# Expert tiles: gate and up with standing weights copied per tile into four fixed buffers, tokens moving, and no transposes of the gated rows

## The edit

Gate and up now have the weights standing and the transposed rows moving: three blocks of 128 weight columns each for gate and up, so that the gated rows come out already transposed and go into the down product as they are. `tr`, its PSUM bank and ACT's copy `hmT` are gone, and the order of parts loses one step. The standing weights are read at a fixed place: SP copies the 768 gate and up columns of the tile's expert (128 x 768 f32) from `WA` or `WB` into one of four buffers `wide`, one DMA a tile, with an own read of the table. That copy for tile t-4 is issued just ahead of the rows of tile t, and those of the last four tiles behind the loop.

```diff
@@ -177,7 +178,7 @@
 FOLDS = 2 * E1
 TABLE = ([], [], ["cnt", "y", "big", "nt", "end", "ge", "e", "pst", "start", "dc", "dcl", "pc", "cs", "cn", "ec",
                   "er", "off", "rw", "rwi", "nv", "mb"])
-TILE = [["th"], ["g", "u"], ["tr"], ["y"], ["ht"], ["ge"], ["hc"], ["hid"], ["yv", "ix"]]
+TILE = [["th"], ["g", "u"], ["y"], ["ht"], ["ge"], ["hid"], ["yv", "ix"]]
 
 
 def a0_names():
@@ -323,8 +324,8 @@
             out += merged(*[chunks[step - k][k] for k in range(depth) if 0 <= step - k < B])
         if f < len(FFNS):
             out.append(("table", f, 0, ""))
-            for i in range(-1, NTILES[f] + 2):
-                for ahead, part in ((1, "th"), (0, "gu"), (-1, "tr"), (-2, "y")):
+            for i in range(-1, NTILES[f] + 1):
+                for ahead, part in ((1, "th"), (0, "gu"), (-1, "y")):
                     if 0 <= i + ahead < NTILES[f]:
                         out.append(("tile", f, i + ahead, part))
     return out
@@ -403,12 +404,12 @@
         hT = shared("hT", [P, 2, P])
         ge = shared("ge", [P, 2, F1])
         hm = shared("hm", [P, 2, F1])
-        hmT = shared("hmT", [P, 2, F1])
         yv = shared("yv", [P, SENT, P])
         tab = shared("tab", [P, 8, NT_MAX])
         tabe = shared("tabe", [P, 8, E0])
         bias = nc.alloc_sbuf_tensor_at("bias", [P, SLOTS, BIAS], BF16, offset=mt_at)
         got = nc.alloc_sbuf_tensor_at("got", [P, SLOTS, ROW], F32, offset=mt_at + 2 * SLOTS * BIAS)
+        wide = nc.alloc_sbuf_tensor_at("wide", [P, WSLOTS, 2 * F1], F32, offset=mt_at + 2 * SLOTS * BIAS + 4 * SLOTS * ROW)
         bsplit = nc.alloc_sbuf_tensor_at("bsplit", [P, 3, BIAS], BF16, offset=rows_at)
 
         def small(name, rows=P):
@@ -629,7 +631,21 @@
                 sp.wait_ge(table_steps[2].sem, table_steps[2].value(f, "rwi"))
                 for i in range(2):
                     sp.wait_ge(s_rows[i], 16 * 2 * TILES * (B // 2) * (f + 1))
+                def wide_of(t):
+                    g = TILE0[f] + t
+                    e = sp.value_load(tabi[0:1, 0, t:t + 1], min_val=0, max_val=EXPERTS[layer] - 1)
+                    if g == 0:
+                        sp.wait_ge(fold_steps[1].sem, fold_steps[1].value(FOLDS - 1, "fc"))
+                    if f == 2 and t == 0:
+                        sp.wait_ge(s_w2, 16)
+                    if g >= WSLOTS:
+                        sp.wait_ge(on["u"].sem, on["u"].value(g - WSLOTS, "u"))
+                    src = expert_weights(layer)[:, bass.ds(e * (2 * WIDE[layer]), 2 * F1)]
+                    sp.dma_start(wide[:, g % WSLOTS, :], src).then_inc(s_wide[g % WSLOTS], 16)
+
                 for t in range(NTILES[f]):
+                    if t >= WSLOTS:
+                        wide_of(t - WSLOTS)
                     g = TILE0[f] + t
                     slot = g % SLOTS
                     at = sp.value_load(tabi[0:1, 1, t:t + 1], min_val=0, max_val=E1 * REGION - P)
@@ -640,6 +656,8 @@
                         e = sp.value_load(tabi[0:1, 0, t:t + 1], min_val=0, max_val=E1 - 1)
                         sp.dma_start(bias[0:3, slot, :], bias_d[bass.ds(e, 1), :, :].rearrange("e k n -> (e k) n"))\
                             .then_inc(s_tbias[slot], 16)
+                for t in range(NTILES[f] - WSLOTS, NTILES[f]):
+                    wide_of(t)
                 if f == 1:
                     sp.wait_ge(on["y"].sem, on["y"].value(TILE0[1] + NTILES[1] - 1, "y"))
                     sp.dma_start(WA[:, 0:W3_COLS], w3_in).then_inc(s_w3, 16)
@@ -1038,36 +1056,27 @@
                 if part == "gu":
                     if t == 0:
                         after(table_steps[2], f, "er")
-                    if g == 0:
-                        after(fold_steps[1], FOLDS - 1, "fc")
-                    e = pe.value_load(tabi[0:1, 0, t:t + 1], min_val=0, max_val=EXPERTS[layer] - 1)
                     after(on["ht"], g, "ht")
+                    pe.wait_ge(s_wide[g % WSLOTS], 16 * (g // WSLOTS + 1))
                     if g > 1:
                         after(on["ge"], g - 2, "ge")
                     for k, name in enumerate("gu"):
                         if name == "u" and g > 1:
                             after(on["hid"], g - 2, "hid")
-                        out = PS[:, 2 * k + odd, 0:fw]
-                        last = mm(out, hT[:, odd, :], w[:, bass.ds(e * (2 * fw) + k * fw, fw)], start=True, stop=True)
+                        for i in range(3):
+                            at = k * fw + i * P
+                            last = mm(PS[:, 2 * k + odd, i * P:(i + 1) * P], wide[:, g % WSLOTS, at:at + P], hT[:, odd, :],
+                                      start=True, stop=True)
                         last.then_inc(on[name].mark(name), 1)
-                if part == "tr":
-                    after(on["hid"], g, "hid")
-                    if g > 0:
-                        after(on["hc"], g - 1, "hc")
-                    for k in range(3):
-                        n = min(P, fw - k * P)
-                        last = nc.tensor.transpose(PS[0:n, TR_BANK, k * P:(k + 1) * P], hm[:, odd, k * P:k * P + n],
-                                                   small("ident"))
-                    last.then_inc(on["tr"].mark("tr"), 1)
                 if part == "y":
                     e = pe.value_load(tabi[0:1, 0, t:t + 1], min_val=0, max_val=EXPERTS[layer] - 1)
-                    after(on["hc"], g, "hc")
+                    after(on["hid"], g, "hid")
                     if g > 1:
                         after(on["yv"], g - 2, "yv")
                     out = PS[:, YT_BANK + odd, 0:P]
                     for k in range(3):
                         n = min(P, fw - k * P)
-                        last = mm(out, hmT[0:n, odd, k * P:(k + 1) * P],
+                        last = mm(out, hm[0:n, odd, k * P:(k + 1) * P],
                                   w[0:n, bass.ds(e * (3 * P) + (WAT[layer]["down"] + k * P), P)],
                                   start=k == 0, stop=layer == 2 and k == 2)
                     if layer == 1:
@@ -1426,12 +1435,7 @@
                     use_set(GELU_SET if layer == 1 else SILU_SET)
                     if g > 1:
                         after(on["hid"], g - 2, "hid")
-                    run(ge[:, odd, 0:fw], PS[:, odd, 0:fw], ACT.Gelu if layer == 1 else ACT.Silu).then_inc(on["ge"].mark("ge"), 1)
-                if part == "tr":
-                    after(on["tr"], g, "tr")
-                    if g > 1:
-                        after(on["y"], g - 2, "y")
-                    run(hmT[:, odd, :], PS[:, TR_BANK, 0:3 * P], ACT.Copy).then_inc(on["hc"].mark("hc"), 1)
+                    run(ge[:, odd, :], PS[:, odd, 0:3 * P], ACT.Gelu if layer == 1 else ACT.Silu).then_inc(on["ge"].mark("ge"), 1)
 
             def middle():
                 act.wait_ge(s_bias, 16)
@@ -2129,8 +2133,8 @@
                     after(on["ge"], g, "ge")
                     after(on["u"], g, "u")
                     if g > 1:
-                        after(on["tr"], g - 2, "tr")
-                    v.tensor_tensor(hm[:, odd, 0:fw], ge[:, odd, 0:fw], PS[:, 2 + odd, 0:fw], ALU.mult)\
+                        after(on["y"], g - 2, "y")
+                    v.tensor_tensor(hm[:, odd, :], ge[:, odd, :], PS[:, 2 + odd, 0:3 * P], ALU.mult)\
                         .then_inc(on["hid"].mark("hid"), 1)
                 if part == "y":
                     after(on["y"], g, "y")
```

More of the change, by code:

```diff
@@ L62 @@
 SLOTS = 8
+WSLOTS = 4
 SENT = 4
@@ L272 @@
 G_BANK, U_BANK, GATE_BANK, Y_BANK, A_BANK, B_BANK = 0, 2, 4, 5, 6, 7
-TR_BANK, TH_BANK, YT_BANK = 4, 5, 6
+TH_BANK, YT_BANK = 5, 6
 RA_BANK, RB_BANK = 2, 4
@@ L475, in build @@
         s_tbias = [sem(f"s_tbias{i}") for i in range(SLOTS)]
+        s_wide = [sem(f"s_wide{i}") for i in range(WSLOTS)]
         s_sent = [sem(f"s_sent{i}") for i in range(SENT)]
```

## What the kernel has to compute

```python
def _L1_ffn_ref(x, Ws1, bs1, Ws2, bs2, We1, be1, We2, be2, Wr, br):
...
    def _geglu(h):
        a, g = jnp.split(h, 2, axis=-1)
        return a * jax.nn.gelu(g, approximate=False)
    ys = _geglu(xf @ Ws1 + bs1) @ Ws2 + bs2
    logits = (xf @ Wr + br) / TAU
    top_val, top_idx = jax.lax.top_k(logits, 2)
    top_w = jax.nn.softmax(top_val, axis=-1)
    onehot = jax.nn.one_hot(top_idx, E, dtype=x.dtype)
    w = jnp.einsum('nke,nk->ne', onehot, top_w)
    h = jnp.einsum('nd,edh->enh', xf, We1) + be1[:, None, :]
    act = _geglu(h)
    yE = jnp.einsum('enh,ehd->end', act, We2) + be2[:, None, :]
    yr = jnp.einsum('end,ne->nd', yE, w)
    return (ys + yr).reshape(B, T, Dm)
```

## The kernel as it stood

| what | value |
|---|---|
| time before, median of 3 runs | 3306.86 us (3305.39 to 3307.37) |
| profiled execution, its own time | 3302.81 us |
| its span in the trace | 3301.0 us |
| PE busy | 2656.5 us, 80% of the span |
| DVE, ACT, POOL busy | 57%, 46%, 17% |
| DMA packets, bytes | 82630, 121.84 MB |
| chain that ended last, by engine | PE 46%, DVE 15%, ACT 10% |
| chain, by line | L1051 (`gu`) 12%, L1070 (`y`) 6%, L1059 (`tr`) 3% |

### One profiled run, no edit

One profiled execution on the slowest core, in us unless ns is written; L12 is line 12 of the kernel. 1 busy time (PEld: TensorE's weight loads), 2 busy tenths in 40 slices (PEclk: granted clock), 3 DMA queues, 4 the chain that ended last, 5 costly groups with the idle time before them and its releaser, 6 DMA issues.

```text
span 3301.0 us, 38704 instructions
## 1 busy us (share of the span) xinstructions
PE 2656.5 (80%) x9027; PEld 1377.4 (42%) x9058; DVE 1876.4 (57%) x4151; ACT 1509.6 (46%) x2502; POOL 549.6 (17%) x553
## 2 busy tenths in 40 slices
PE   6997767689997997677766997779786997966669
PEld 2443222234443675233323774457553774312223
DVE  5766888867645333888873333433244333667846
ACT  3444455344455443556552443334343442345543
POOL 0000000000025232011213332433124331000000
PEclk9998888899998998788887998789888999967779
DMA  9200000000001111000002112111111111000000
GB/s 398 91 0 0 0 0 0 0 0 0 0 18 35 46 50 48 7 20 13 14 15 90 51 47 80 39 49 54 49 39 35 51 54 57 0 0 0 0 3 22
DMA packets 82630, 121.84 MB, mean 37 GB/s; under 512 B 16045, under 2 KB 69833, under 8 KB 80292
## 3 DMA queue, kind: packets, MB, share of 16 engines
q1 hardware_dynamic: 64932, 85.76, 7.9%
q0 software_dynamic: 17536, 34.13, 3.1%
HBM read 57.68 MB, written 64.50 MB: 37 GB/s over the span
## 4 chain that ended last, share of the span: by engine, by line
PE 46%; DVE 15%; ACT 10%; issue 5%; POOL 2%; DMA 2%; SPq 0%; DVEq 0%; ACTq 0%; POOLq 0%
PE PS L1051 12%; PE PS L1070 6%; ACT L1197 4%; PE PS L1059 3%; PE PS L733 3%; PE PS L741 2%; DVE MT L1757 2%; PE PS L749 2%; POOL hs_scratch L1560 2%; PE PS L988 2%; DVE WB L1766 2%; PE PS L1037 2%; PE PS L975 1%; DVE MT L1913 1%; PE PS L1129 1%
## 5 line engine op out<-in xcount | busy, mean ns | idle before, releaser
L1560 POOL DMA_INDIRECT hs_scratch<-rows,posi x256 | 261.5, 1022 | 1665.3 <-DVE tcol L1974 988.0
L1197 ACT ACT_TABLE_LOAD x276 | 354.1, 1283 | 97.8 <-DVE WB L1766 59.4
L2133 DVE TENSOR_TENSOR hm<-ge,PS 128x384 f32<-128x384 f32 (+1 forms) x292 | 157.1, 538 | 400.8 <-ACT ge L1429 390.4
L1567 POOL DMA_INDIRECT y_scratch<-yv,yi x292 | 284.3, 974 | 526.6 <-DVE yi L2144 517.5
L1247 ACT ACTIVATE actb<-PS,SM 128x512 f32<-128x512 f32 x144 | 99.0, 687 | 277.9 <-PE PS L733 221.8
L1051 PE MATMUL PS<-WA,hT 128*128 x600 | 223.9, 497 | 1.0 <-ACT hT L1423 1.0
L1051 PE MATMUL PS<-WB,hT 128*128 x568 | 209.4, 492 | 2.2 <-ACT hT L1423 0.8
L1434 ACT ACTIVATE hmT<-PS 128x384 f32<-128x384 f32 x292 | 143.4, 491 | 139.7 <-PE PS L1059 139.7
L1429 ACT ACTIVATE ge<-PS 128x384 f32<-128x384 f32 (+1 forms) x292 | 139.6, 478 | 129.4 <-PE PS L1051 129.1
L2142 DVE TENSOR_SCALAR yv<-PS,got 128x128 f32<-128x128 f32 x292 | 102.4, 351 | 145.8 <-PE PS L1075 83.5
L1423 ACT ACTIVATE hT<-PS 128x128 f32<-128x128 f32 x292 | 81.0, 277 | 222.0 <-PE PS L1037 222.0
(11 more groups left out here) (365 smaller groups left out, 5191.4 us busy)
## 6 DMA issues: line engine op xcount, KB each, us to landing
hs_scratch<-WA SPq DMA_DIRECT2D x12, 2112.0 KB, 41.5
got<-hs_scratch SPq DMA_DIRECT2D x292, 66.0 KB, 1.8
back<-y_scratch SPq DMA_DIRECT2D x32, 512.0 KB, 4.0
WA<-in_w SPq DMA_DIRECT2D x1, 7296.0 KB, 21.1
WB<-in_w SPq DMA_DIRECT2D x1, 4736.0 KB, 14.8
y_scratch<-yv,yi POOLq DMA_INDIRECT x292, 2.2
hs_scratch<-rows,posi POOLq DMA_INDIRECT x256, 2.3
bias<-bias_scratch SPq DMA_DIRECT2D x150, 0.8 KB
```

Of the source, the lines that this page charges most:

```text
L1197: act.preload_act_table_set(name)
L1560: pool.indirect_dma_start(hs_d[:, :], bass.IndirectOffsetOnAxis(ap=posi[:, c % 2, t, k:k + 1], axis=0), rows[:, c % 2, k, t, :], None).the ...
L1567: pool.indirect_dma_start(y_d[:, :], bass.IndirectOffsetOnAxis(ap=yi[:, g % SENT:g % SENT + 1], axis=0), yv[:, g % SENT, :], None, bounds_ ...
L2133: v.tensor_tensor(hm[:, odd, 0:fw], ge[:, odd, 0:fw], PS[:, 2 + odd, 0:fw], ALU.mult)\
```

## Measured

Slower: a run takes 5.5% more time than it did.

The changed kernel takes 3491.02 us (median of 3 runs, 3482.54 to 3495.27) against 3306.86 us before: a ratio of 1.0554, with a 95% interval of 1.0522 to 1.0586. The profiled execution took 3495.27 us, with a span of 3493.5 us.

What follows compares the result with a forecast made beforehand. The prediction took SP's DMA issues to bound layer 1, with layer 2 about even: 3306.9 us plus 132 for layer 1 less 10 given back at starts and ends, about 3425 us, range 3345 to 3475 us.

Steps and rivals of the forecast that it cites:

- PE alone would need 2.4 to 2.75 us a tile: Tile stages: transposes gone, twelve shorter passes for four; PE gains up to 0.3 us on each of 292 tiles.
- SP becomes the bound with a third issue at 1.2 us: Layer 1 tile stages: three SP issues make 3.6 us a tile against 2.70, +132 us on 150 tiles.
- Layer 2 would break even within 10 us: Layer 2 tile stages: two SP issues take 2.3 to 2.4 us a tile, about what PE needed before.
- Some 10 us would come back at the ends in layer 1: Stage starts and ends: PE work hidden there and the dropped pipeline stage give back about 10 us.
- The way to the other side: All tile stages: SP prepares copies while waiting or issuing, under 0.3 us; total about 3250 us; chance of faster 0.10.

## Review

### Why the prediction was right in its cause and too low in its size

The main cause of the 184 us is SP, the engine that only issues DMAs. With its third table read and issue it needs 3.84 us for a layer 1 tile (median steps 1.35, 1.23 and 1.25 us) where PE set 2.70 us before; 150 tiles at 1.14 us more are 171 us. In layer 1 it now waits for no other engine; before, it waited for DVE to free its row buffers (14.4 us in 173 us). Three runs show that it sets the pace. With PE's work as before and only the copies added, the kernel took 3533.3 us. With one table read of SP's three left out, at the same bytes and the same work on PE, the changed kernel fell from 3491.0 to 3418.9 us. With the copies issued by ACT it fell to 3229.9 us, 2.2% faster than the kernel before. The Trainium skill says in DMA: Bandwidth & Descriptors (Issuing engines are not separate DMA queues) that DMAs of all issuing engines run on the same 16 DMA engines, and that issuing from several saves only the sequencer's time, which it calls usually small beside the DMA itself. Here that time was not small: it was the pace of the stage, and moving one of SP's three issues took 261 us off.

Point by point:

- PE alone would need 2.4 to 2.75 us a tile: right in layer 1, and better than that in layer 2. Where PE found its weights it needed 2.43 us in layer 1, and 2.12 us in layer 2 with the copies issued by ACT. The removed transposes were a real gain; SP hid it.
- SP becomes the bound with a third issue at 1.2 us, 3.6 us a layer 1 tile: the mechanism was right, the size was the step that failed. The sum took all three steps as in the kernel before (1.12 and 1.27 us, and 1.2 for the new one), as if the size of a copy did not matter to the engine that issues it. But the second issue behind a copy of 384 KB comes 0.24 us later: the step from row load to bias was 1.35 us with full copies, and 1.10 to 1.11 us with copies of 64 KB or 4 KB. The part of the step that grew is SP's table read, from 0.27 to 0.52 us. With 128 of the 768 columns copied, a sixth of the bytes at as many DMAs, the changed kernel took 3429.3 us, 4 us from the forecast of 3425. So close a match is partly luck: layer 1 still lost 139 us where 122 were forecast, and layer 2 gained 15 where nothing was.
- Layer 2 would break even within 10 us: it lost 14 us (5.5 and 8.7). The same delay is the reason: 2.56 us a tile in place of 2.3 to 2.4. With a sixth of the bytes it was 2.31 us, and the two stages together 29 us shorter than in the changed kernel.
- Some 10 us would come back at the ends in layer 1: they did not. Each of its stages grew by 88 to 89 us, where 75 tiles at 1.14 us make 85.5. The first copy is issued behind four pairs of row and bias loads, and the first gate and up starts 12.8 us behind the first row load (1089.72 - 1076.88), against 5.4 before (1080.94 - 1075.52).
- The way to the other side, SP preparing the copy in time that it does not need, at about 3250 us: SP had no such time. With the copies issued by ACT the kernel came near that price, at 3229.9 us, but by another sum. Layer 2 gave 54 us, since PE's tile fell from 2.47 to 2.12 us; layer 1 gave only 19, since SP still set its pace there, at 2.60 us a tile with the row and bias loads alone (2.39 where it ran free before), its table reads grown by the copied bytes.

The measured time lies 16 us above the top of the range, 3475 us. By stages of the profiled executions the forecast missed 69 us: some 39 us are rounds of 3.84 us in layer 1 in place of 3.6, some 16 us are the ends of layer 1's stages, and 14 us are layer 2.

### What to carry to other kernels

Count what a tile costs on the engine that only issues: here each DMA with a place read from a table cost 1.1 to 1.35 us of its sequence, 4 KB or 384 KB alike but for the longer reads while a copy's bytes moved. That is not busy time in the profile and is seen only as the distance of two issues. Read that distance where the engine waits for nobody, at the start of a stage, add the new issue, and set it beside the tile's time before trading work on PE for a DMA. Leave room for reads that grow when the new DMA moves much. Then ask which other engine has room for the issue, or whether one read can serve two DMAs: the same change lost 5.5% with its copies on SP and won 2.2% with them on ACT.

### What the runs showed of the hardware that was not expected

- SP's table reads take longer while the bytes of a large copy move. In the changed kernel a read behind a row load took 0.27 us in the median where no packet of a copy was moving (21 reads) and 0.52 us where packets were (271 reads). The packets of a 384 KB copy moved from 1.16 to 2.30 us behind the start of its issue, so the read directly behind the copy's issue was over by then (0.27 us) and the second one was caught. The step with that second read was 1.35 us in place of 1.11 in layer 1, 1.31 in place of 1.06 in layer 2, and 1.71 in place of 1.27 where the bias load stood between.
- It is the bytes and not the number of pieces: SP's queue moved 106980 packets with copies of 384, 64 and 4 KB alike, and with 64 KB the read took 0.27 us. Nor is it SP's own queue: with the copies issued by ACT, SP's read for a row load in layer 2 took 0.67 us, against 0.27 before the change. What the read and the moving bytes share is not shown.
- A table read with its two checks is some 0.58 us of a step of 1.10 (read 0.27, then 0.31 to the first instruction of the issue, with copies of 4 KB). Most of the rest is the issue, of which the queue shows 0.34 us for a row load, 0.50 for a copy and 0.30 for a bias load. The read behind a bias load took 0.49 us even in the kernel before, without any copy; why is open.
- With PE's work as before, full copies in layer 2 gave 2.71 us a tile, more than SP's 2.56 and more than PE's 2.47. SP there waited at the row load for DVE to free a buffer (25.0 us in all in 174 us), and PE at gate and up. With 4 KB copies the same kernel ran at 2.44 us. Why the two add up there is open; the changed kernel does not show it.
